# Gated attention: one feature projection and one value or gate projection in each head pair, norms one pair later

### What does this kernel compute?

```python
def _L1_attn_ref(x, w_qkv, w_gate, w_out):      # H, D = 16, 64
    qkv = (x @ w_qkv).reshape(b, t, 3, H, D)
    q, k, v = (qkv[:, :, 0], qkv[:, :, 1], qkv[:, :, 2])
    gate = jax.nn.sigmoid((x @ w_gate).reshape(b, t, H, D))
    q = jax.nn.elu(q) + 1.0
    k = jax.nn.elu(k) + 1.0
    k_cum = jnp.cumsum(k, axis=1)
    kv = jnp.cumsum(k[..., None, :] * v[..., :, None], axis=1)
    numerator = jnp.einsum('bthj,bthij->bthi', q, kv)
    denominator = jnp.einsum('bthj,bthj->bth', q, k_cum)
    out = numerator / (denominator[..., None] + 1e-06)
    out = out * gate
    return out.reshape(b, t, H * D) @ w_out
...
x = _layernorm(x + _L1_attn_ref(x, ...), axis=-1)
```

### What does the change do?

`stage_c` alone changes. Unit 2m is now always a feature unit; unit 2m+1 is a value unit in even pairs and a gate unit in odd ones (`slot`). All engines follow this order, and the counts that they wait for are taken from it (`freed`). The scores of a pair wait for the features of that pair alone instead of for all of the batch. DVE takes unit 2m-1 after the scores of its pair and unit 2m after the gating, in all pairs. The normalisation of batch b-2 moves from pair 2 to pair 3.

```diff
@@ -1744,7 +1744,8 @@
     V = TT * HALF
     PROJ = QK + 2 * V
     ACT_FREES = QK + V
-    assert PROJ == 2 * PAIRS
+    FEATURES, VALUES, GATE = range(3)
+    assert PROJ == 2 * PAIRS == 2 * QK
 
     x_in = c.sb("c_x_in", [P, 2, TT, D])
     xTh = c.sb("c_xTh", [P, 2, N], F16)
@@ -1817,6 +1818,16 @@
             b = B - 2 + p
             body(b, p, False, b + 1 < B, b + 2 < B)
 
+    def slot(k):
+
+        if k % 2 == 0:
+            return FEATURES, k // 2
+        return (VALUES, GATE)[k // 2 % 2], k // 4
+
+    def freed(k):
+
+        return sum(slot(j)[0] != VALUES for j in range(k + 1))
+
     def finishing(b):
 
         return isinstance(b, int) and b < 2 * (FIN_GROUPS - FIN_BEFORE)
@@ -1947,32 +1958,33 @@
                 nc.tensor.matmul(out, lhs_h, rhs_l, start=False, stop=False)
                 return nc.tensor.matmul(out, lhs_l, rhs_h, start=False, stop=True)
 
-            def bank_used(b, u):
-
-                if u < 2:
+            def bank_used(b, k):
+
+                if k < 2:
                     if not zero(b):
-                        pe.wait_ge(proj_free, (b - 1) * ACT_FREES + ACT_FREES - 1 + u)
-                elif u - 2 < QK:
-                    pe.wait_ge(proj_free, b * ACT_FREES + u - 1)
-                elif u - 2 < QK + V:
-                    pe.wait_ge(vl_ready, b * V + u - 2 - QK + 1)
+                        pe.wait_ge(proj_free, (b - 1) * ACT_FREES + freed(PROJ - 2 + k))
+                    return
+                kind, r = slot(k - 2)
+                if kind == VALUES:
+                    pe.wait_ge(vl_ready, b * V + r + 1)
                 else:
-                    pe.wait_ge(proj_free, b * ACT_FREES + u - 2 - V + 1)
-
-            def project(b, p, u):
-
-                if u == 0:
+                    pe.wait_ge(proj_free, b * ACT_FREES + freed(k - 2))
+
+            def project(b, p, k):
+
+                if k == 0:
                     pe.wait_ge(xTl_ready, b + 1)
-                bank_used(b, u)
-                bank = ps_proj[u % 2]
-                if u < QK:
+                bank_used(b, k)
+                bank = ps_proj[k % 2]
+                kind, r = slot(k)
+                if kind == FEATURES:
                     for s in range(2):
-                        c0 = (u % 2) * HD + (2 * (u // 2) + s) * P
+                        c0 = (r % 2) * HD + (2 * (r // 2) + s) * P
                         last = halves(bank[:, s * N:(s + 1) * N], w["C_wh"][:, c0 // P, :], w["C_wl"][:, c0 // P, :],
                                       xTh[:, p, :], xTl[:, p, :])
                 else:
-                    t, h = divmod((u - QK) % V, HALF)
-                    c0 = (2 + (u - QK) // V) * HD + h * BANK
+                    t, h = divmod(r, HALF)
+                    c0 = (2 if kind == VALUES else 3) * HD + h * BANK
                     s = slice(t * P, (t + 1) * P)
                     at = slice(c0 // P, (c0 + BANK) // P)
                     last = halves(bank[:, :].rearrange("p (n d) -> p n d", d=P), xTh[:, p, s], xTl[:, p, s],
@@ -1981,8 +1993,8 @@
 
             def scores(b, p, m):
 
-                if m == 0:
-                    pe.wait_ge(feat_free, 2 + b * QK + QK)
+                if m % 2 == 0:
+                    pe.wait_ge(feat_free, 2 + b * QK + m + 2)
                 for s in range(2):
                     pe.wait_ge(sc_lo, b * H + 2 * m + s + 1)
                 for s in range(2):
@@ -2059,18 +2071,18 @@
                     act.wait_ge(proj_ready, (b - 1) * PROJ)
                 nc.scalar.copy(xTh[:, p, :], ps_turn[:, 0:N]).then_inc(xTh_ready, 1)
 
-            def take(b, p, u):
-
-                bank = ps_proj[u % 2]
-                act.wait_ge(proj_ready, b * PROJ + u + 1)
-                if u < QK:
-                    act.wait_ge(feat_free, b * QK + u + 1)
-                    nc.scalar.activation(ex[:, u % 2, :], bank[:, :], ACT.Exp, scale=SCALE)
-                    nc.scalar.activation(re[:, u % 2, :], bank[:, :], ACT.Relu, scale=SCALE).then_inc(proj_free, 1)
+            def take(b, p, k):
+
+                bank = ps_proj[k % 2]
+                kind, r = slot(k)
+                act.wait_ge(proj_ready, b * PROJ + k + 1)
+                if kind == FEATURES:
+                    act.wait_ge(feat_free, b * QK + r + 1)
+                    nc.scalar.activation(ex[:, r % 2, :], bank[:, :], ACT.Exp, scale=SCALE)
+                    nc.scalar.activation(re[:, r % 2, :], bank[:, :], ACT.Relu, scale=SCALE).then_inc(proj_free, 1)
                     return
-                kind, r = divmod(u - QK, V)
                 t, h = divmod(r, HALF)
-                if kind == 0:
+                if kind == VALUES:
                     nc.scalar.mul(vh[:, p, t, 8 * h:8 * h + 8, 0:DH], bank[:, :].rearrange("p (m e) -> p m e", e=DH),
                                   SCALE).then_inc(vh_ready, 1)
                 else:
@@ -2132,18 +2144,19 @@
                 nc.vector.tensor_tensor(xTl[:, p, :], ps_turn[:, 0:N], xTh[:, p, :], ALU.subtract)\
                     .then_inc(xTl_ready, 1)
 
-            def take(b, p, u):
-                if u < QK:
-                    out = (qT, kT)[u % 2][:, p, 2 * (u // 2):2 * (u // 2) + 2, :].rearrange("p m q -> p (m q)")
-                    dve.wait_ge(proj_free, b * ACT_FREES + u + 1)
-                    nc.vector.scalar_tensor_tensor(out, ex[:, u % 2, :], 1.0, re[:, u % 2, :], ALU.min, ALU.add)\
+            def take(b, p, k):
+                kind, r = slot(k)
+                if kind == FEATURES:
+                    out = (qT, kT)[r % 2][:, p, 2 * (r // 2):2 * (r // 2) + 2, :].rearrange("p m q -> p (m q)")
+                    dve.wait_ge(proj_free, b * ACT_FREES + freed(k))
+                    nc.vector.scalar_tensor_tensor(out, ex[:, r % 2, :], 1.0, re[:, r % 2, :], ALU.min, ALU.add)\
                         .then_inc(feat_free, 1)
-                elif u < QK + V:
-                    t, h = divmod(u - QK, HALF)
-                    dve.wait_ge(vh_ready, b * V + u - QK + 1)
+                elif kind == VALUES:
+                    t, h = divmod(r, HALF)
+                    dve.wait_ge(vh_ready, b * V + r + 1)
                     heads = slice(8 * h, 8 * h + 8)
                     nc.vector.scalar_tensor_tensor(vl[:, p, t, heads, 0:DH],
-                                                   ps_proj[u % 2][:, :].rearrange("p (m e) -> p m e", e=DH), SCALE,
+                                                   ps_proj[k % 2][:, :].rearrange("p (m e) -> p m e", e=DH), SCALE,
                                                    vh[:, p, t, heads, 0:DH], ALU.mult, ALU.subtract)\
                         .then_inc(vl_ready, 1)
 
@@ -2196,19 +2209,17 @@
                     elif next1:
                         score_lo(b + 1, 0)
                         score_lo(b + 1, 1)
-                    if next1 and 0 < m <= QK // 2:
+                    if next1 and m > 0:
                         take(b + 1, 1 - p, 2 * m - 1)
-                    if next1 and m >= QK // 2:
-                        take(b + 1, 1 - p, 2 * m)
                     gate_att(b, p, m)
                     if next1:
-                        take(b + 1, 1 - p, 2 * m if m < QK // 2 else 2 * m + 1)
+                        take(b + 1, 1 - p, 2 * m)
                     if m == 5 and next2:
                         x_lo(b + 2, p)
                     if m == 1 and past:
                         add_residual(b - 2)
                         variance(b - 2)
-                    if m == 2 and past:
+                    if m == 3 and past:
                         normalise(b - 2)
                     finish_part(b, m)
```

### What does the profiler show before the change?

How to read it: one execution, slowest core, us unless ns; L and a number is a source line. 1 busy time by engine, 2 the same in 40 slices (tenths; PEclk the granted TensorE clock), 3 DMA queues, 4 the chain that set the end, 5 groups by cost and what they waited for, 6 DMA issues and landing times. The chain is left out here.

```text
span 1462.4 us, 36380 instructions
## 1 busy us (share of the span) xinstructions
PE 1222.8 (84%) x12795; PEld 843.4 (58%) x12795; DVE 1085.3 (74%) x2798; ACT 848.4 (58%) x1809; POOL 831.4 (57%) x938
## 2 busy tenths in 40 slices
PE   5999999984888888878899868888888998898576
PEld 3778777772344444435666535666566666666443
DVE  4888888873677778655546758888989978887367
ACT  5777777752565556542222237766666777776174
POOL 0343343343466334884566518888887878877433
PEclk9999999996898889888899989988989999999788
DMA  6333334335422112212324200232221114112301
GB/s 202 66 71 85 85 87 93 75 58 150 87 44 38 30 26 37 59 44 52 86 83 99 75 21 16 41 60 44 48 44 38 34 35 59 41 32 42 47 15 44
DMA packets 225346, 87.54 MB, mean 60 GB/s; under 512 B 193203, under 2 KB 218548, under 8 KB 225206
## 3 DMA queue, kind: packets, MB, share of 16 engines
q1 hardware_dynamic: 217814, 65.86, 22.7%
q0 software_dynamic: 5824, 14.69, 3.3%
q10 hardware_dynamic: 1568, 5.11, 0.9%
HBM read 18.38 MB, written 16.52 MB: 24 GB/s over the span
## 5 line engine op out<-in xcount | busy, mean ns | idle before, releaser
L1880 POOL TENSOR_SCALAR_AFFINE_SELECT c_sc<-c_sc 128x1024 f16<-128x1024 f16 x128 | 159.1, 1243 | 95.9 <-DVE c_sc L2152 95.0
L217 POOL TENSOR_TENSOR a_onhl<-a_on,a_onhl 128x384 f16<-128x384 f32 (+1 forms) x96 | 90.2, 944 | 210.1 <-ACT a_onhl L392 210.0
L2152 DVE SCALAR_TENSOR_TENSOR c_sc<-c_ps_sc,c_sc 128x384 f16<-128x384 f32 x256 | 130.0, 548 | 44.1 <-ACT c_sc L2086 43.4
L970 ACT ACTIVATE b_probs<-b_ps_st 128x384 f32<-128x384 f32 x256 | 112.0, 491 | 76.7 <-PE b_ps_st L856 72.2
L1990 PE MATMUL c_ps_sc<-c_qT,c_kT 64*128 64x256 f32 x512 | 96.2, 449 | 48.5 <-DVE c_sc L2152 48.1
L1098 DVE TENSOR_REDUCE b_negmax<-b_ps_sc 128x4 f16<-128x512 f32 (+1 forms) x128 | 116.6, 955 | 22.7 <-PE b_ps_sc L835 22.7
L2086 ACT ACTIVATE c_sc<-c_ps_sc 128x384 f16<-128x384 f32 x256 | 112.5, 497 | 34.4 <-PE c_ps_sc L1992 34.0
L1660 ACT ACTIVATE m_hh<-m_ps_h 128x512 f16<-128x512 f32 x78 | 46.6, 597 | 139.3 <-PE m_ps_h L1611 134.2
L670 POOL TENSOR_SCALAR_AFFINE_SELECT b_probs<-b_probs 128x1024 f32<-128x1024 f32 x64 | 72.3, 1130 | 96.6 <-ACT b_probs L970 96.4
L2007 PE MATMUL c_ps_att<-c_vh,c_sc 128*128 128x65 f16 x1536 | 95.5, 197 | 18.7 <-POOL c_sc L1880 18.5
L1863 POOL TENSOR_TENSOR c_oghl<-c_og,c_oghl 128x256 f16<-128x256 f32 x128 | 109.2, 853 | 1.0 <-ACT c_oghl L2094 1.0
(11 more groups left out here) (324 smaller groups left out, 4357.5 us busy)
## 6 DMA issues: line engine op xcount, KB each, us to landing
moe_rows<-fin_xy ACTq DMA_DIRECT2D x2, 2496.0 KB, 11.4
moe_out<-fin_tiles SPq DMA_DIRECT2D x78, 64.0 KB
a_piece<-in_L_ffn_W_dram POOLq DMA_DIRECT2D x8, 512.0 KB, 6.1
a_x_in<-in_L_attn_x_dram SPq DMA_DIRECT2D x16, 128.0 KB, 5.5
out_dram<-d_final SPq DMA_DIRECT2D x8, 256.0 KB, 2.3
b_x_in<-x_all SPq DMA_DIRECT2D x14, 128.0 KB, 2.2
c_x_in<-x_all SPq DMA_DIRECT2D x14, 128.0 KB, 2.5
a_piece<-in_L_attn_w_qkv_dram POOLq DMA_DIRECT2D x3, 512.0 KB, 5.4
```

The lines of the kernel that those rows point to most:

```text
L217: nc.gpsimd.tensor_tensor(onhl[:, p, t, 1, m0 * P:m1 * P], on[:, n % 2, 0:(m1 - m0) * P], onhl[:, p, t, 0, m0 * P:m1 * P], ALU.subtract).t ...
L970: nc.scalar.activation(probs[:, g % 2, hh, :], ps_st[hh % 2][:, 0:SC], ACT.Exp, scale=EXP_SCALE)\
L1880: nc.gpsimd.affine_select(out=diag, in_=diag, compare_op=ALU.is_ge, fill=0.0, base=0, pattern=[[0, 4], [0, 2], [1, P]], channel_multiplier ...
L2152: nc.vector.scalar_tensor_tensor(sc[:, (h // 2) % 2, 1, h % 2, :], ps_sc[h % 2][:, 0:SC], SCALE, sc[:, (h // 2) % 2, 0, h % 2, :], ALU.mul ...
```

### What were the times without the change?

| | before |
|---|---|
| median of 3 runs | 1462.44 us (1461.96 to 1464.74) |
| profiled execution: its own time | 1464.17 us |
| profiled execution: span | 1462.4 us |
| mean granted PE clock | 0.915 |
| PE busy | 1222.8 us, 84% |
| DVE busy | 1085.3 us, 74% |
| ACT busy | 848.4 us, 58% |
| POOL busy | 831.4 us, 57% |

### What was expected?

PE with its value bank waits was taken to set the batch: 25.9 + 3.3 = 29.2 us against 28.4. Plain batches 5, the nine others 4, the first batch's projections 1: 10 us more, 1472 us, range 1454 to 1484.

### What happened to the run time?

The kernel now needs 0.57% more time.

The changed kernel takes 1470.35 us, the median of 20 runs (1463.98 to 1476.6). The kernel before, run beside it 20 times, takes 1462.39 us. The ratio is 1.0057 with a 95% interval of 1.0041 to 1.0073, so the change makes the kernel slower by about 8 us, or 0.6%. The profiled execution of the changed kernel took 1470.49 us, with a span of 1468.8 us and a mean granted PE clock of 0.921 (0.915 before). The spans of the two profiled executions, the only ones that can be taken apart, differ by 6.4 us.

What follows compares the result with a forecast made beforehand.

Steps and rivals of the forecast that it cites:

- PE idled only while DVE was full: Gated attention batch, 28.40 us: PE has gaps only where DVE is full; these 2.85 us are what the change can win.
- PE would get the value bank 3.2 us after it began the pair's scores: Second projection of a pair: 1.6 until DVE starts, 1.5 for its work, 0.1 hand-over; 3.2 us instead of 2.07 unhindered.
- it happens in four pairs of eight: Wait for the value bank: occurs in four of a batch's eight head pairs, two with output projection and two without.
- their price, 3.3 us a batch: Value bank waits: 1.1 us lost in each of two pairs without output projection, 0.55 in two with it; 3.3 a batch.
- these waits lie over DVE's heavy pairs: Plain batch: the value bank waits overlap the pairs where DVE is heavily loaded, which then cost nothing more.
- The length of the plain batch without the waits: Plain gated attention batch before adding the value bank waits: taken as 25.9 us; with 3.3 added, 29.2 against 28.4.
- The time from the second projection to the next scores: PE within a head pair: next scores start 0.83 us after the second projection, so an unhindered pair takes 2.90.
- The plain batches together: Six batches without routed layer work: each 0.8 us longer, 5 us over the six.
- The nine batches with the end of the routed layer: Batches carrying the routed layer's end, where DVE is fuller: estimated 0.4 us longer each, 4 us in all.
- the first batch's projections: Projections for the first batch, now alternating: about 1 us longer.
- The way to the other side: DVE reaches values early enough, only about 1.3 of 2.85 us stay: 1.5 less in 15 batches, 1440; chance of faster 0.18.

### Why was the prediction right, and where a term was off?

The main cause of the 8 us is the wait of PE for the bank of a value unit. In the new order a value unit is followed in its bank by the next pair's value or gate unit, and DVE reads the value unit only behind its score work. In the nine batches that also carry the end of the routed layer, PE waits 33.8 us for that bank, where it waited 1.2 before, and its waits in all rise from 43.7 to 51.0 us; these batches lose 5.0 us. In five plain batches, which carry none of it, PE waits 12.6 us for the bank, where before it waited 13.9 us for the score banks and nothing for this one. They lose 0.9 us all the same, since each wait for a value bank makes its pair about 0.16 us longer than the idle time that is printed for it (1.14 against 0.98). With DVE taking the value unit ahead of the scores, and nothing else changed, the kernel takes 1461.5 us instead of 1470.4, and the nine batches take 294.4 us instead of 299.1 (294.0 before the change).

- That PE idled only while DVE was full, and that the change would win there, was right for the plain batches. The second heavy pair falls from 4.23 us to 2.66, and the waits for the score banks are gone.
- That PE would get the value bank 3.2 us after it began the pair's scores was right: 3.22 us, made of 1.54 until DVE starts, 0.93 and 0.60 for its two pieces of work and 0.15 for the hand-over. That it happens in four pairs of eight was right as well (20 waits in five batches), and so was their price, 3.3 us a batch: by the starts of PE's scores they add 3.2.
- That these waits lie over DVE's heavy pairs, which then cost nothing more, was right. In a kernel whose GpSimd work had been cut, with the bank given back by ScalarE's copy instead of by DVE (the values' low part came from a constant tile), a plain batch fell from 28.6 us to 26.5; with the wait left in place, cutting GpSimd's work, and with it 1.3 us of DVE's, did not shorten the plain batch at all.
- The length of the plain batch without the waits, 25.9 us, was the mis-sized term: it is 25.4, so that the batch takes 28.6 us and not 29.2, 0.2 longer than before and not 0.8. The time from the second projection to the next scores was taken as 0.83 us from a feature unit of six matmuls. A value or gate unit of three longer matmuls takes 0.75 (1186.32 to 1187.07), so a pair without output projection takes 2.83 us and not 2.90, which is 0.3 us in four pairs. The pairs with output projection take 3.48, as the prediction's own figures give. The rest of the 25.9 had no working: eight pairs of 2.90 with 0.58 more in four of them make 25.5. The plain batches together lost 1 us and not 5.
- The nine batches with the end of the routed layer lost 5.0 us, where 4 had been estimated at 0.4 each without any working, and the first batch's projections, up to the low part of its first scores, about 0.4 (19.54 to 19.97 us), where 1 had been. The sum was 10 us, against 8 between the medians and 6.4 between the profiled executions. That it came out close is in part luck: half of it had been put down to plain batches, which lost only 1, and the largest loss fell where the estimate was a guess.
- The way to the other side, DVE reaching the values in time because ScalarE no longer waits for features, did not happen: DVE is held by its own order of work. Once the order was changed by hand, the kernel was level with the one before (0.9982, interval 0.9955 to 1.0009) and not faster by 20 us.

The two halves of the change are not independent. The normalisation moved alone, in the old order, changed nothing (1462.5 us). The new order with the normalisation left where it was took 1494.1 us. Moving it is what keeps the new order from costing 2%.

What stays open is why the nine batches won nothing when the bank was given back early with GpSimd's work left whole (301.9 us against 299.1). Slower DVE work in them fits (DVE busy rose from 259.9 to 279.1 us), and with GpSimd's work cut the same early return won 5.2 us there (274.2 to 269.0), but no run separates the slower DVE from GpSimd's own load. It is open too why a wait for a value bank costs PE 0.16 us beyond its idle time.

### What carries over to other kernels?

When units take turns in two banks, ask for each bank who reads it last and where that read stands in the reader's own order; a unit that two engines read should not be followed at once by another in its bank. Evening out an engine's load wins only what the next wait in line leaves: here, in a plain batch, 2.2 us were won and 2.3 given back. Before a piece of work is moved off a wait, check which operations of the other engines it will then lie beside.

### What did the runs show of the hardware?

**DVE and GpSimd hold each other up.** DVE's combination of a feature unit reads two float32 tiles of SBUF. It takes 0.68 us by itself, and took 0.99 and 1.21 us in two cases where GpSimd's mask was running when it began. With the value ahead of the scores the key unit begins at 1235.75, while a mask runs from 1235.32 to 1236.42, and ends at 1236.96, 0.54 after the mask: most of its 0.68 us lies behind the mask's end. In the other direction, a value operation with both inputs in SBUF that begins 0.15 us ahead of the mask stretches the mask from 1.10 to 1.48 us. With the mask and the low part of the gated output cut to a quarter, key units took 684 ns on average. The Trainium skill, "SBUF — State Buffer", section "Who interferes with whom", says that a DVE instruction with two SBUF inputs contends with a GpSimd instruction that reads SBUF, that the port pair which they share is an exclusive lock, and that the order of issue decides who blocks. These traces agree: whichever began second was the one that took longer, by 0.31 and 0.53 us for the key unit and by 0.38 for the mask.

**PE's clock fell after a wait of 2.15 us, but not each time.** In the new order with the normalisation in pair 2, PE had worked 1.43 us of 3.58 when it resumed, and the granted clock was 0.59 on average over the next 4.1 us and 1.00 after it. A matmul of 512 columns then took 0.43 us until the next one started (1237.91 to 1238.34), and 0.22 at the full clock (1186.54 to 1186.76 in the changed kernel). The same happened in four of five plain batches (waits of 2.10 and 2.15 us); in the fifth a wait of 2.15 us, with PE busy 1.44 us of 3.58, was followed by 4.1 us at 1.00. The fall made a batch about 1.5 us longer (31.3 against 29.8). The Trainium skill, "TensorE: Matmul & The Clock Gate", section "What's actually happening", says that the clock has two levels, 1.2 and 2.4 GHz, and depends on how busy the engine has been; a mean of 0.59 is then mostly the lower one, and the matmul's doubled time agrees. Waits of 1.0 us (after) and 1.5 us (before) left the clock at 1.00 in plain batches. In the nine batches that carry the routed layer's end it was 0.92 before and 0.95 after, so the clock is no part of the 8 us.
